# Spline attention: tanh written over the clipped scores' PSUM banks, the clip in two halves, and new instruction orders on four engines

**Profile.** One profiled execution on the slowest core, in us unless ns is written; L12 is line 12 of the kernel. 1 busy time (PEld: TensorE's weight loads), 2 busy tenths in 40 slices (PEclk: granted clock), 3 DMA queues, 4 the chain that ended last, 5 costly groups with the idle time before them and its releaser, 6 DMA issues. The chain is left out here.

```text
span 8484.9 us, 160875 instructions
## 1 busy us (share of the span) xinstructions
PE 6665.1 (79%) x52568; PEld 4066.2 (48%) x52568; DVE 6493.4 (77%) x8488; ACT 5894.8 (69%) x8624; POOL 5438.2 (64%) x3590
## 2 busy tenths in 40 slices
PE   5676689989678888876888888688888867888886
PEld 3444447767544444443444444344444434444443
DVE  3323374444489999987999999499999969999997
ACT  4325002223189999986999899399999958999996
POOL 3314000000088888876888888388888858888885
PEclk7788799999899999998999999799999989999998
DMA  1000000000100000001000000200000010000001
GB/s 64 17 11 27 0 0 0 0 0 0 47 8 0 0 0 0 0 2 29 0 0 0 0 0 0 62 1 0 0 0 0 0 31 1 0 0 0 0 0 39
DMA packets 44706, 72.18 MB, mean 9 GB/s; under 512 B 8928, under 2 KB 40448, under 8 KB 42016
## 3 DMA queue, kind: packets, MB, share of 16 engines
q1 hardware_dynamic: 41296, 70.25, 3.1%
q10 hardware_dynamic: 3288, 0.33, 0.0%
HBM read 50.69 MB, written 19.73 MB: 8 GB/s over the span
## 5 line engine op out<-in xcount | busy, mean ns | idle before, releaser
L1389 POOL TENSOR_TENSOR a_s<-a_s,a_v 128x784 f32<-128x784 f32 x1568 | 2910.2, 1857 | 568.2 <-ACT a_s L1563 521.3
L1425 PE MATMUL a_right_sides<-a_s,diag_d 128*128 128x392 f32 x6272 | 2470.5, 541 | 233.3 <-DVE a_prob L1470 212.8
L1425 PEld LDWEIGHTS a_right_sides<-a_s,diag_d 128*128 128x128 f32 x6272 | 1237.0, 210 | 1074.3 <-issue 420.0
L1497 DVE SCALAR_TENSOR_TENSOR a_kan<-a_s,spline_c,a_kan 128x784 f32<-128x784 f32 x1568 | 1629.5, 1039 | 112.4
L1437 PE MATMUL a_turned<-ident,a_prob 128*112 128x128 f32 x5488 | 937.3, 296 | 854.0 <-ACT a_probT L1570 661.2
L1382 POOL TENSOR_TENSOR a_inner<-a_inner,a_x 128x784 f32<-128x784 f32 x784 | 1453.8, 1854 | 65.4
L1437 PEld LDWEIGHTS a_turned<-ident,a_prob 128*112 128x112 f32 x5488 | 584.3, 138 | 1116.4 <-ACT a_probT L1570 718.2
L1546 ACT ACTIVATE a_a<-a_x 128x784 f32<-128x784 f32 x784 | 672.2, 857 | 509.6 <-DVE a_x L1476 506.8
L1449 PEld LDWEIGHTS a_weighed<-a_probT,a_V 112*64 112x64 f32 x21952 | 755.8, 138 | 491.2 <-issue 434.8
L1449 PE MATMUL a_weighed<-a_probT,a_V 112*64 112x64 f32 x21952 | 945.9, 229 | 0.2
L1507 DVE CUSTOM_DVE_ANT_0 a_prob<-a_kan,a_prob 128x784 f32<-128x784 f32 x784 | 764.1, 975 | 153.9 <-DVE a_kan L1497 153.9
(11 more groups left out here) (182 smaller groups left out, 7840.0 us busy)
## 6 DMA issues: line engine op xcount, KB each, us to landing
rows<-bias_rows_dram SPq DMA_DIRECT2D x112, 91.0 KB
X<-in_x_dram SPq DMA_DIRECT2D x4, 1568.0 KB, 15.0
v_dram<-V SPq DMA_DIRECT2D x14, 448.0 KB, 3.1
a_K<-k_dram SPq DMA_DIRECT2D x8, 784.0 KB, 9.5
QO<-q_dram SPq DMA_DIRECT2D x8, 784.0 KB, 12.8
a_V<-v_dram SPq DMA_DIRECT2D x4, 1568.0 KB, 22.1
f_R<-rinv_dram SPq DMA_DIRECT2D x8, 784.0 KB, 7.6
out_dram<-X SPq DMA_DIRECT2D x4, 1568.0 KB, 10.2
```

The costliest lines, as they stand in the source:

```text
L1389: eng.tensor_tensor(s, s, v, ALU.mult).then_inc(cubed, 1)
L1425: mm = eng.matmul(up[:, j, 0:SUB], steps[i][:, :], cubes[g][:, SUB * j:SUB * (j + 1)], start=(i == 0), stop=(i == 1))
L1497: eng.scalar_tensor_tensor(F, banked((s1, s2)[j][g][:, :]), c[:, 3 + j:4 + j], F, ALU.mult, ALU.add).then_inc(left_added, 1)
```

**Timings so far.**

- median of three runs: 8487.42 us (8485.4 to 8491.7)
- the profiled execution's own time: 8486.63 us
- its span: 8484.9 us
- busy over the span: TensorE, VectorE: 6665.1 us, 6493.4 us
- busy over the span: ScalarE, GpSimd: 5894.8 us, 5438.2 us
- mean granted TensorE clock: 0.916

**Computes.**

```python
# layer 3: x is (2, 256, 56, 56); 4 heads of 32; N = 56 * 56 = 3136
q, k, v = proj(Wq), proj(Wk), proj(Wv)
sim = einsum('bhnd,bhdm->bhnm', q, k) / sqrt(32)
xs = clip(sim, -6, 6)
kan = base_w * silu(xs) + einsum('...k,k->...', b_splines(xs), coef)   # cubic, 5 intervals on [-6, 6]
attn = softmax(kan, axis=-1)
out = einsum('bhnm,bhmd->bhnd', attn, v)
x = x + einsum('bihw,ci->bchw', out, Wo)
```

**Change tried.**

- ScalarE's tanh writes the scores' banks (`S`) in place of the sum's (`F`); `add_tanh` reads it there, and the next scores wait for that.
- The clip of 784 columns becomes two of 392, one for each bank.
- The lists of all four engines are laid anew. On VectorE the sum of a group runs three groups behind its clip (two before), the halves of the clip stand between and behind the two `left` terms, and the gate moves to the end of the group. On ScalarE and GpSimd another instruction now stands between most pairs of which the second reads the first's result.
- `v1` and `v2` get two buffers each.

```diff
...
         x = [sb(f"x{g}", [P, QUART]) for g in range(4)]
-        a, v1, v2 = sb("a", [P, QUART]), sb("v1", [P, QUART]), sb("v2", [P, QUART])
+        a = sb("a", [P, QUART])
+        v1 = [sb(f"v1{g}", [P, QUART]) for g in range(2)]
+        v2 = [sb(f"v2{g}", [P, QUART]) for g in range(2)]
         s1 = [sb(f"s1{g}", [P, QUART]) for g in range(4)]
...
-                def inner_part(g):
-                    def stage(eng, t, r):
-                        n, y = 4 * t + g, inner[g % 2][:, :]
-                        eng.wait_ge(clipped, n + 2)
-                        eng.wait_ge(with_tanh, n + 1)
+                def line(g):
+                    def stage(eng, t, r):
+                        n = 4 * t + g
+                        eng.wait_ge(clipped, 2 * n + 4)
+                        eng.wait_ge(with_tanh, n + 2)
                         eng.sem_inc(waits_met_p, 1)
-                        eng.tensor_scalar(y, x[g][:, :], c[:, 0:1], c[:, 1:2], ALU.mult, ALU.add).then_inc(line_made, 1)
-                        eng.wait_ge(line_made, n + 1)
+                        eng.tensor_scalar(inner[g % 2][:, :], x[g][:, :], c[:, 0:1], c[:, 1:2], ALU.mult, ALU.add).then_inc(line_made, 1)
+                    return stage
+
+                def square(g):
+                    def stage(eng, t, r):
+                        y = inner[g % 2][:, :]
+                        eng.wait_ge(line_made, 4 * t + g + 1)
                         eng.tensor_tensor(y, y, x[g][:, :], ALU.mult).then_inc(inner_made, 1)
...
                 def cube(g, j):
                     def stage(eng, t, r):
-                        n, s, v = 4 * t + g, (s1, s2)[j][g][:, :], (v1, v2)[j][:, :]
+                        n, s, v = 4 * t + g, (s1, s2)[j][g][:, :], (v1, v2)[j][g % 2][:, :]
                         eng.wait_ge(s_ready, 2 * n + j + 1)
...
-                pool.sem_inc(cubed, 2)
+                pool.sem_inc(cubed, 4)
                 pool.wait_ge(loaded, 80)
...
                 for g in range(4):
-                    g1, l1 = (g - 1) % 4, int(g < 1)
+                    (g1, l1), (g2, l2) = (((g - back) % 4, int(g < back)) for back in (1, 2))
                     if g == 3:
                         order.append((stage_q, -1))
-                    order += [(cube(g1, 1), l1), (inner_part(g1), l1), (cube(g, 0), 0)]
+                    order += [(line(g2), l2), (cube(g2, 1), l2), (square(g2), l2), (cube(g1, 0), l1)]
                 pool.tensor_copy(q[0][:, :], QO[:, 0:QT3]).then_inc(q_ready, 1)
...
                     def stage(eng, t, r):
...
                             eng.wait_ge(q_ready, t + 1)
-                        eng.wait_ge(clipped, 4 * t + g + 1)
+                        eng.wait_ge(clipped, 8 * t + 2 * g + 2)
+                        eng.wait_ge(with_tanh, 4 * t + g + 1)
                         for j in range(2):
...
                         for i, cubes in enumerate((s1, s2)):
-                            eng.wait_ge(cubed, 2 * n + i + 3)
+                            eng.wait_ge(cubed, 2 * n + i + 5)
                             for j in range(2):
...
                 pe.wait_ge(loaded, 80)
-                pipeline(pe, TILES3, [(weigh(6), 3), (right_side(2), 1), (scores(0), 0), (turn(1), 2),
-                                      (weigh(0), 2), (turn(2), 2), (right_side(3), 1), (scores(1), 0), (weigh(1), 2), (turn(3), 2),
-                                      (weigh(2), 2), (turn(4), 2), (right_side(0), 0), (scores(2), 0), (weigh(3), 2), (turn(5), 2),
-                                      (weigh(4), 2), (turn(6), 2), (right_side(1), 0), (scores(3), 0), (weigh(5), 2), (turn(0), 1)])
+                pipeline(pe, TILES3, [(scores(0), 0), (right_side(2), 1), (weigh(5), 3), (weigh(6), 3), (turn(0), 2),
+                                      (scores(1), 0), (right_side(3), 1), (turn(1), 2), (weigh(0), 2), (turn(2), 2),
+                                      (scores(2), 0), (right_side(0), 0), (weigh(1), 2), (turn(3), 2), (weigh(2), 2), (turn(4), 2),
+                                      (scores(3), 0), (right_side(1), 0), (weigh(3), 2), (turn(5), 2), (weigh(4), 2), (turn(6), 2)])
...
             def _(dve):
...
-                def clip(g):
-                    def stage(eng, t, r):
-                        eng.wait_ge(s_made, 4 * t + g + 9)
-                        eng.tensor_scalar(banked(x[g][:, :]), S, 6.0, -6.0, ALU.min, ALU.max).then_inc(clipped, 1)
-                    return stage
-
-                def base(g):
+                def clip(g, j):
+                    def stage(eng, t, r):
+                        if j == 0:
+                            eng.wait_ge(s_made, 4 * t + g + 9)
+                        eng.tensor_scalar(x[g][:, SUB * j:SUB * (j + 1)], scp[:, j, 0:SUB], 6.0, -6.0, ALU.min, ALU.max).then_inc(clipped, 1)
+                    return stage
+
+                def add_tanh(g):
                     def stage(eng, t, r):
                         n = 4 * t + g
+                        eng.wait_ge(all_added, n + 1)
                         eng.wait_ge(tanh_made, n + 1)
                         eng.wait_ge(inner_made, n + 1)
-                        eng.scalar_tensor_tensor(F, F, half_base[:, :], banked(inner[g % 2][:, :]), ALU.mult, ALU.add).then_inc(with_tanh, 1)
-                        eng.wait_ge(with_tanh, n + 3)
+                        eng.scalar_tensor_tensor(F, S, half_base[:, :], banked(inner[g % 2][:, :]), ALU.mult, ALU.add).then_inc(with_tanh, 1)
+                    return stage
+
+                def times_x(g):
+                    def stage(eng, t, r):
+                        n = 4 * t + g
+                        eng.wait_ge(with_tanh, n + 4)
                         eng.scalar_tensor_tensor(F, F, linear[:, :], banked(x[g][:, :]), ALU.add, ALU.mult).then_inc(based, 1)
...
                 def left(g, j):
                     def stage(eng, t, r):
                         n = 4 * t + g
-                        eng.wait_ge(cubed, 2 * n + j + 3)
+                        eng.wait_ge(cubed, 2 * n + j + 5)
                         if j == 0:
...
-                dve.sem_inc(clipped, 1)
-                dve.sem_inc(with_tanh, 2)
+                dve.sem_inc(clipped, 2)
+                dve.sem_inc(with_tanh, 3)
                 dve.sem_inc(left_added, 8)
...
                 for g in range(4):
-                    g2, l2 = (g - 2) % 4, int(g < 2)
-                    order += [(gate(g2), l2), (clip(g), 0), (base(g2), l2), (left(g2, 0), l2), (left(g2, 1), l2), (add_right(g2), l2)]
-                    if g == 1:
+                    (g2, l2), (g3, l3) = (((g - back) % 4, int(g < back)) for back in (2, 3))
+                    order += [(add_tanh(g3), l3), (times_x(g3), l3), (left(g3, 0), l3), (clip(g, 0), 0), (left(g3, 1), l3),
+                              (clip(g, 1), 0), (add_right(g3), l3), (gate(g2), l2)]
+                    if g == 2:
                         order.append((row_max, 1))
...
                 def tanh(g):
                     def stage(eng, t, r):
                         n = 4 * t + g
-                        eng.wait_ge(clipped, n + 2)
-                        eng.wait_ge(all_added, n + 1)
-                        eng.activation(F, banked(x[g][:, :]), ACT.Tanh, scale=0.5).then_inc(tanh_made, 1)
-                    return stage
-
-                def first_knot(g):
+                        eng.wait_ge(clipped, 2 * n + 8 if not isinstance(t, int) else min(2 * n + 8, 8 * TILES3 + 2))
+                        if isinstance(t, int) and n + 3 > 4 * TILES3:
+                            eng.wait_ge(with_tanh, n + 3)
+                        eng.activation(S, banked(x[g][:, :]), ACT.Tanh, scale=0.5).then_inc(tanh_made, 1)
+                    return stage
+
+                def magnitude(g):
                     def stage(eng, t, r):
                         n = 4 * t + g
-                        eng.wait_ge(clipped, n + 2)
+                        eng.wait_ge(clipped, 2 * n + 4)
                         eng.wait_ge(v_ready, 3 * n + 3)
                         eng.activation(a[:, :], x[g][:, :], ACT.Abs).then_inc(v_ready, 1)
+                    return stage
+
+                def beyond(g, j):
+                    def stage(eng, t, r):
+                        n = 4 * t + g
                         eng.wait_ge(v_ready, 3 * n + 4)
-                        eng.wait_ge(cubed, 2 * n + 1)
-                        eng.activation(v1[:, :], a[:, :], ACT.Relu, bias=-KNOT_IN).then_inc(v_ready, 1)
-                        eng.wait_ge(v_ready, 3 * n + 5)
-                        eng.wait_ge(left_added, 2 * n + 1)
+                        eng.wait_ge(cubed, 2 * n + 1 + j)
+                        eng.activation((v1, v2)[j][g % 2][:, :], a[:, :], ACT.Relu, bias=(-KNOT_IN, -KNOT_OUT)[j]).then_inc(v_ready, 1)
+                    return stage
+
+                def squared(g, j):
+                    def stage(eng, t, r):
+                        n = 4 * t + g
```

(51 more changed lines are left out.)

**Forecast.** VectorE was taken to set the pace, at 7.19 us a group before and 6.84 after. With 20 us for lag and 27 for jitter, 8487 - 274 + 20 + 27 = 8260 us, range 8190 to 8390.

**Outcome.** New time over old: 0.9625, so faster.

The changed kernel takes 8169.32 us (median of four runs, 8168.85 to 8169.81) against 8486.41 us; the ratio is 0.9625, with a 95% interval of 0.9611 to 0.9639. The profiled execution has a span of 8166.7 us (8484.9 before).

The account below looks back on a forecast made before the run.

Parts of the forecast that it names:

- 6.84 us a group and 274 us: VectorE's steps in the new order sum to 6.84 us, 0.35 less for each of 784 groups, 274 us.
- Half a clip: VectorE's clip of 392 columns, estimated from two rows to take about 0.56 us and step 0.47.
- The other engines keep up: ScalarE 6.6, GpSimd 6.4 (then about 6.5 to 6.6) and TensorE 6.0 us stay below VectorE's 6.84 a group.
- The loop through the scores' banks: Scores, clip, tanh, tanh term, next scores: 1.78 us hides tanh, 2.1 hides scores; both expected to fit, with small losses.
- The principle: On VectorE dependence between neighbours is the price: independent ones overlap by 0.09 us, dependent ones lose about 0.04 to 0.20.
- A tenth of the gain: Allowance for jitter between nearly equal engines, 27 us added to the forecast time.
- The additional lag at the four starts and ends: Extra lag of the new order at the four starts and ends, said to cost some 20 us.

**Why the prediction was right in its mechanism and wrong in its range.**

**The main cause.** The time fell by 317 us because VectorE, which waits for almost nothing in this stage, no longer has three of its instructions (the second left term, the sum with maximum, and the row maximum once a tile) directly behind the one whose result they read. A group of 784 columns costs the sum of the steps between its starts, and that went from 7.194 to 6.829 us: the steps from the two left terms to what follows fell from 1.074 and 1.237 us to 0.944 each, as half a clip now stands behind each. Undoing the second of the two alone (the clip in one piece, so that the sum again directly follows the second left term) gave 8381.95 us, 213 us more, and that step was back at 1.23 us. The first, 0.130 us a group, was not undone by itself; it is read from the steps. Over 784 groups the steps make 286 us, and the row maximum, with its old place put back alone, another 29. The prediction put this at 6.84 us a group and 274 us; the trace has 6.83 and 286.

**Half a clip.** It was estimated from a 448-column and a 784-column instruction at 0.56 us with a step of 0.47. Measured: 0.557 and 0.476.

**The other engines keep up.** The prediction argued from busy times: ScalarE 6.6, GpSimd 6.4 and TensorE 6.0 us within a group of 6.84, with GpSimd, at 6.5 to 6.6 in the end, called nearest, though its own figure for ScalarE was no smaller. They did keep up (in 40 us of the changed kernel ScalarE is busy 36.29 and GpSimd 37.65, which is 6.2 and 6.4 us a group), but the argument was too thin, and that it held with the list as laid was in part luck. With ScalarE's list alone laid otherwise, so that its copies of the turned probabilities came 3.1 and 5.8 us behind the start of tanh instead of 1.5 and 5.0, the kernel took 8742.27 us at the same work. TensorE waits for these copies, so their place has to fit, and not only the sum of ScalarE's work. The spread pairs on ScalarE and GpSimd, a large part of the diff, are worth nothing by themselves: with those pairs put back and the copies early, which is ScalarE's order of the kernel before, the kernel took 8164.72 us.

**The loop through the scores' banks.** The prediction gave it 1.78 us for tanh and 2.1 us for the scores and expected both to fit. They do: no row of VectorE's group has idle time. The scores start 0.06 us behind the end of the tanh term and take 0.89, and the clip that reads them starts 2.13 us behind that end. What it did not say is what the move is for. With tanh in the sum's banks again and all else changed, the kernel took 8730.76 us: tanh has to wait for the sum, VectorE starts the tanh term 1.98 instead of 1.77 us behind the sum, and ScalarE's copies come about 0.9 us later. The longer step makes 111 us of the 561 that were lost; the other 450 lie in the groups with the row maximum, where TensorE stood idle 3.26 us for a copy and then ran at the lower clock. Whether copies placed earlier would have saved these 450 us, and what the move is worth in VectorE's old order, was not tried. Shown is that the new lists as they are need it.

**The steps that failed.** There are three, and all point the same way. Each of the first two alone is more than the 21 us by which the time lies below the range.

- The row maximum was overlooked: the sum of the forecast has no term for it. It stood directly behind the sum that it reads and now has the gate between; with its old place put back alone the kernel took 8198.76 us, 29 us more. The principle was the prediction's own, applied to the left terms and not to this pair.
- A tenth of the gain, 27 us, was set aside for jitter between nearly equal engines, without a row for it. None is seen: in ordinary groups the mean lay 0.029 us above the median before and 0.015 after.
- The additional lag at the four starts and ends was set at 20 us. From the first clip to the reciprocal of the row sums that follows the last tile a pass takes 1471.2 us before and 1392.4 after (medians of the four), 78.8 less, while from the first to the last sum with maximum it is 80.4 less; so the starts and ends cost 1.6 us a pass, about 6 us in all.

27 + 14 + 29 and the 12 us by which the group's gain exceeded 274 make 82 of the 91 us between 8260 and 8169. The last 9 lie in the fewer long groups (the means fell by more than the medians, about 7 us in all) and in the spread between runs.

**The price of a dependent neighbour.** For dependent neighbours these traces show steps of 1.07 to 1.24 us at a duration of 1.04, and for neighbours that do not read each other 0.944 at the same duration. The Trainium skill, page "VectorE: DVE Perf Modes", section "The DRAIN you can't avoid", says that the next instruction does not start until the pipeline behind the one before is empty, that one that is not held starts earlier, and that semaphores in a chain of copies cost nothing extra. A step of 0.944 us at a duration of 1.04 goes with the second of these statements and not with the first. A neighbour that waits for a semaphore and also reads the result costs 0.13 to 0.29 us more here than an independent one, so the third does not carry over to it, and the order of the instructions changes the price; the measurement decides.

**What to carry to other kernels.**

Where one engine issues without waits, add up the steps between its starts, and look for each instruction that directly follows the one it reads; a half-size independent instruction in between paid 0.13 and 0.29 us each time here, and cost 0.07 for the extra instruction. Before such an order is laid, ask which buffer keeps the filler from standing there (here tanh held the sum's banks). And place the small instructions that another engine waits for, such as the copies out of PSUM for TensorE, by when that engine needs them: moving the first of each two from 1.5 to 3.1 us behind the start of tanh in a list of unchanged work, and the second from 5.0 to 5.8, cost 573 us.

**What the runs showed of the hardware that was not expected.**

- A dependent step on VectorE depends on the pair: 1.069 us (tanh term to times x), 1.147 (times x to left term), 1.074 (left term to left term) and 1.237 (left term to sum with maximum), at durations of 1.03 to 1.04 us. Independent neighbours overlap by 0.07 to 0.09 us: half clips (0.557 long, step 0.476) and whole ones (0.967, 0.884) by 0.08, left terms by 0.09.
- TensorE's granted clock falls in its longer pauses for copies. In the changed kernel its pauses are 0.7 to 1.4 us and a stretch of 600 us has a granted clock of 1.00, the level of 2.4 GHz. With the dependent pairs of ScalarE and GpSimd put back and the copies late (9210.15 us) it stood idle 3.37 us from 3507.3 us on; in that pause the granted clock fell to 1.2 GHz, the next right side took 4.52 us instead of 2.90, and VectorE waited 1.65 us for it. Three windows there, ahead of the fall, at the lower level, and behind:

```profile
3500.00:3509.60 9.60, 6.86 (x74) 4.10 (x72) 8.86 (x12) 7.31 (x11) 7.70 (x5) 1.00 0.00 0
3509.80:3516.40 6.60, 5.72 (x17) 2.84 (x18) 4.50 (x7) 4.78 (x8) 5.47 (x6) 0.50 0.00 0
3516.60:3530.00 13.40, 10.63 (x109) 6.14 (x107) 11.00 (x15) 11.02 (x16) 9.76 (x6) 1.00 0.00 0
```

  Over 600 us the means are 1.00 in the changed kernel and 0.87 in this one:

```profile
3000.00:3600.00 600.00, 500.15 (x4428) 286.44 (x4427) 586.36 (x823) 545.76 (x781) 564.74 (x369) 1.00 0.00 0
```

```profile
3000.00:3600.00 600.00, 481.33 (x3687) 267.65 (x3687) 494.31 (x687) 481.54 (x651) 475.65 (x309) 0.87 0.00 0
```

  The first row is of the changed kernel, the second of the one with the pairs put back; in all these rows the busy times (with counts) are of TensorE, its weight loads, VectorE, ScalarE and GpSimd, and then comes the granted clock, 1.00 for 2.4 GHz and 0.50 for 1.2. The slower one has 3687 matmuls in the 600 us where the other has 4428, and TensorE's busy time is nearly the same, so that a busy TensorE is here a slow one. The Trainium skill, page "TensorE: Matmul & The Clock Gate", section "Part 1: The HAM clock gate", says that the clock is set by how busy the array has been recently; the rows agree, as the clock falls in a pause and is full where the pauses are short.
- How far the loss feeds on itself (late scores, late clip, late tanh, late copy, the next pause) was not tried; that it is gone when the copies come early, with the same pairs put back, is shown by the 8164.72 us. Without the pairs, late copies gave 8742.27 us, and with them 9210.15; which part of these 468 us is the pairs' own, and which is the copies' still later place, stays open.
